# Causal attention of a graph and mixture-of-experts layer: values in four 32-column tiles, row sums from a running total on GpSimd, and residual rows made by ScalarE

**Profiler page.** The page is one execution under the profiler, slowest core; times in us unless marked ns, Lnnn a source line. Parts: engine busy times, 40 slices in busy tenths (PEclk is TensorE's granted clock), DMA queues, the critical chain, the costliest instruction groups (busy, mean ns, idle before and its releaser), DMA issues.

```text
span 995.4 us, 18494 instructions
## 1 busy us (share of the span) xinstructions
PE 843.3 (85%) x6268; PEld 520.6 (52%) x6268; DVE 716.8 (72%) x1523; ACT 546.8 (55%) x841; POOL 319.3 (32%) x368
## 2 busy tenths in 40 slices
PE   3669999999997678898598989989998991699990
PEld 2458888888886523343244333333342221588880
DVE  5889999999998974476376777768774124377773
ACT  2458888888886414463454344544456662366650
POOL 3410000000004701343234617351413524177672
PEclk9899999999999968799799999999999995799995
DMA  9203544635532359999200001000000000222215
GB/s 323 107 2 139 218 196 154 258 141 208 207 138 39 93 187 149 150 150 143 68 1 1 1 12 38 10 9 1 33 1 0 22 12 3 55 75 68 75 60 206
DMA packets 57621, 93.33 MB, mean 94 GB/s; under 512 B 4748, under 2 KB 49000, under 8 KB 53690
## 3 DMA queue, kind: packets, MB, share of 16 engines
q1 hardware_dynamic: 53754, 85.27, 32.9%
q0 software_dynamic: 3776, 6.88, 2.0%
HBM read 63.67 MB, written 24.27 MB: 88 GB/s over the span
## 4 chain that ended last, share of the span: by engine, by line
PE 39%; DVE 28%; issue 19%; POOL 7%; DMA 4%; ACT 2%; SPq 0%; DVEq 0%; POOLq 0%; ACTq 0%
PE ps L1548 13%; PE ps L1527 7%; DVE U L987 6%; PE ps L1692 5%; PE ps L1495 5%; DVE tmp L980 5%; DVE cm L1096 4%; POOL slot_outs L661 3%; DMA half_bytes<-in_w 2%; DVE U L910 2%; PE ps L1704 2%; POOL adj_bytes L562 1%; POOL U L554 1%; PE ps L1416 1%; POOL H L547 1%
## 5 line engine op out<-in xcount | busy, mean ns | idle before, releaser
L1096 DVE TENSOR_REDUCE cm<-ps 128x2 f32<-128x512 f32 (+1 forms) x364 | 224.5, 667 | 109.6 <-PE ps L1495 108.5
L792 ACT ACTIVATE tmp<-ps 128x1024 f32<-128x1024 f32 (+1 forms) x182 | 180.4, 993 | 217.2 <-PE ps L1527 178.4
L1548 PE MATMUL ps<-tmp,V 128*64 128x512 f32 (+1 forms) x728 | 198.0, 622 | 23.1 <-ACT tmp L792 19.0
L1416 PE MATMUL ps<-half_bytes 128*128 128x256 f16 x1014 | 139.6, 275 | 1.4 <-DVE half_bytes L952 1.4
L1429 PE MATMUL ps<-Qs,U 128*128 128x257 f16 x676 | 131.5, 274 | 3.0 <-DVE U L987 1.3
L1431 PE MATMUL ps<-Qs,U 128*128 128x129 f16 x676 | 122.3, 221 | 0.0
L1495 PE MATMUL ps<-Ks,Qs 128*128 128x256 f16 (+1 forms) x728 | 113.3, 279 | 7.0 <-DVE cm L1096 7.0
L714 ACT ACTIVATE tmp<-ps 128x512 f32<-128x512 f32 x169 | 100.9, 597 | 33.2 <-PE ps L1416 32.5
L980 DVE SCALAR_TENSOR_TENSOR tmp<-adj_bytes,tmp 128x512 f32<-128x512 int32 x169 | 115.2, 682 | 3.1 <-ACT tmp L714 2.7
L1527 PE MATMUL ps<-Qs,Ks 128*128 128x512 f16 (+1 forms) x364 | 114.8, 388 | 1.2 <-DVEq L1118 1.2
L987 DVE TENSOR_TENSOR U<-tmp,U 128x512 f16<-128x512 f32 x169 | 115.1, 681 | 0.1
(11 more groups left out here) (164 smaller groups left out, 1114.8 us busy)
## 6 DMA issues: line engine op xcount, KB each, us to landing
adj_bytes<-in_adj SPq DMA_DIRECT2D x26, 1664.0 KB, 10.0
slot_rows<-blank SPq DMA_DIRECT2D x6, 2405.0 KB, 42.6
half_bytes<-in_w SPq DMA_DIRECT2D x3, 1536.0 KB, 10.2
Qs<-slot_rows SPq DMA_DIRECT2D x33, 130.0 KB, 2.2
adj_bytes<-in_rope SPq DMA_DIRECT2D x1, 3328.0 KB, 11.6
Qs<-half_bytes SPq DMA_DIRECT2D x24, 64.0 KB, 2.0
slot_outs<-Qs POOLq DMA_INDIRECT x66, 2.6
X<-in_x SPq DMA_DIRECT2D x2, 512.0 KB, 7.5
```

The source lines that it names most:

```text
L792: act.activation(dst, pair, ACT.Exp, scale=SCALE).then_inc(e_ready, 1)
L1096: dve.tensor_reduce(cm[:, t, 2 * g:2 * g + 2, j:j + 1].rearrange("p h j -> p (h j)"), row_bank(a_seen)[:, 0:2 * keys].rearrange("p (h k) - ...
L1416: ins = pe.matmul(ps[:, m % GRING, w * BT:(w + 1) * BT], qa[:, 0, jt * P:(jt + 1) * P], ka[:, 1, i * BT:(i + 1) * BT], start=(k == 0), sto ...
L1548: ins = pe.matmul(dst, V[:, 2 * j + u, g, :], src, start=k == 0, stop=k == slots(i) - 1, skip_group_check=True)
```

**Starting point.**

- median of three runs: 996.56 us (993.39 to 999.08)
- profiled execution: 998.39 us, span 995.4 us
- PE busy: 843.3 us (85%)
- DVE busy: 716.8 us (72%)
- ACT busy: 546.8 us (55%)
- POOL busy: 319.3 us (32%)
- granted TensorE clock: 0.932 of full

**Computes.**

```python
x = x + graph_layer(layernorm(x), adj)          # 3327 x 3327 adjacency
u = layernorm(x)
h = rmsnorm(u, ln1_w)
q, k, v = h @ wq.T, h @ wk.T, h @ wv.T          # 4 query heads, 2 key/value heads, 32 wide; q, k rotated
att = softmax(causal(q @ k.T / sqrt(32)))       # k, v repeated for pairs of heads
y = (att @ v)                                   # heads side by side: 128 features
u = u + y @ wo.T
f = rmsnorm(u, ln2_w)
p = softmax(f @ router_w.T); two best experts, shares normalized
out = sum over the two of share * (silu(f @ w1.T) * (f @ w3.T)) @ w2.T
x = x + u + out
```

**Modification.** V loses its padding: each of the four heads gets a 32-column tile of the array and 256 columns of E. For blocks 2 to 12, POOL adds the tiles of E of all pairs but the last two of the block into a running total (1024 columns; two totals alternate); PE multiplies the total, and the two pairs left out, by ones for the sums, which so lie beside the values in the same rows. Blocks 0 and 1 use the ones for every pair. The ring of E has five buffers; a buffer comes free when the product with V and POOL's add (or the product with ones) have read it. At the end of a block DVE inverts the sums and multiplies the values by them, PE takes the normalized values through Wo with one matmul for each tile of tokens, and DVE adds the product to U. POOL's scaling and adding are gone; its weight splits start at pair 20 instead of 8, one for each pair, and its routing work is laid out pair by pair: three steps for a block, then one tile's scatters at every second pair. The U rows, made by DVE between the projections before, are made by ACT within the attention, two for each block.

```diff
-VM = 64
-VG = HD + 1
-EBUF = 4
+EBUF = 5
-        V = sb("V", [P, NT, NKV, VM], F32)
+        V = sb("V", [P, NT, NKV, HD], F32)
+        total = sb("total", [P, 1024], F32)
...
+        def added(i):
+            return 2 * i if i > 1 else 0
...
-            def attention_out(b):
-                pool.wait_ge(zr_ready, b + 1)
-                for g in range(NKV):
-                    pool.tensor_tensor(Z[:, g, :, :, 0:C], Z[:, g, :, :, 0:C],
-                                       zr[:, g, :, :].unsqueeze(3).to_broadcast([P, 2, 2, C]),
-                                       ALU.mult).then_inc(z_scaled, 1)
-                for g in range(NKV):
-                    for h in range(2):
...
-                        pool.tensor_tensor(U[:, 2 * b:2 * b + 2, :], U[:, 2 * b:2 * b + 2, :], Z[:, g, :, h, 0:C],
-                                           ALU.add).then_inc(out_step, 1)
+            def add_tile(i, k):
+                n = tile_number(i, k)
+                sum_ = totals[i % 2]
+                done = adds_up_to(i)
+                pool.wait_ge(e_ready, n + 1)
+                if k == 2:
+                    if i > 3:
+                        pool.wait_ge(e_summed, rounds_up_to(i - 1))
+                    pool.tensor_tensor(sum_, E[(n - 2) % EBUF], E[n % EBUF], ALU.add).then_inc(e_added, 1)
+                    part = sum_.rearrange("p (a q) -> p a q", q=BT)[:, :, P:BT]
+                    pool.wait_ge(e_added, done + 1)
+                    pool.tensor_tensor(part, part, E[(n - 1) % EBUF][:, 0:2 * BT].rearrange("p (a q) -> p a q", q=P),
+                                       ALU.add).then_inc(e_added, 1)
+                else:
+                    pool.wait_ge(e_added, done + k - 1)
+                    pool.tensor_tensor(sum_, sum_, E[n % EBUF], ALU.add).then_inc(e_added, 1)
...
+            for i in range(NB):
+                for k in range(slots(i)):
+                    if 2 <= k < added(i):
+                        add_tile(i, k)
+                    n = tile_number(i, k)
+                    if weight_of(n):
+                        low_half(n)
+                    routing_along(n)
...
             def exp_tile(i, k):
                 n = tile_number(i, k)
                 act.wait_ge(s_ready, n + 1)
-                wait(act, pv_done, n + 1 - EBUF)
+                if n >= EBUF:
+                    summed, taken = tile_read(n - EBUF)
+                    if summed:
+                        act.wait_ge(e_summed, summed)
+                    else:
+                        act.wait_ge(pv_done, n + 1 - EBUF)
+                        act.wait_ge(e_added, taken)
...
+            def u_rows(i):
+                act.wait_ge(u_ready, 1 if i < LAST else 2)
+                for t in range(2 * i, 2 * i + 2):
+                    act.activation(U[:, t, :], X1[:, t, :], ACT.Identity, scale=stat[:, 3, t:t + 1],
+                                   bias=stat[:, 6, t:t + 1]).then_inc(u_done, 1)
...
-            def shares_of(b):
-                dve.wait_ge(z_read, 2 * (b + 1))
-                dve.reciprocal(zr[:, :, :, :], Z[:, :, :, :, C]).then_inc(zr_ready, 1)
+            def normal_values(b):
+                dve.wait_ge(ot_ready, b + 1)
+                link(dve.reciprocal(OT[:, BT:2 * BT], OT[:, BT:2 * BT]))
+                dve.tensor_tensor(OT[:, 0:BT], OT[:, 0:BT], OT[:, BT:2 * BT], ALU.mult).then_inc(ot_normal, 1)
...
-                for g in range(NKV):
-                    dst = ps[VM * g:VM * g + VM, 6, :].rearrange("p (h q) -> p h q", h=2)
...
-                    ins = pe.matmul(dst, V[:, 2 * j + u, g, :], src, start=k == 0, stop=k == slots(i) - 1,
+                for h in range(NH):
+                    w = BT - q0
+                    ins = pe.matmul(ps[HD * h:HD * h + HD, 6, q0:BT], V[:, 2 * j + u, h // 2, :],
+                                    E[n % EBUF][:, h * w:(h + 1) * w], start=k == 0, stop=k == slots(i) - 1,
                                     skip_group_check=True)
...
+            def ones_by(src, q0, last):
+                w = BT - q0
+                for h in range(NH):
+                    ins = pe.matmul(ps[HD * h:HD * h + HD, 6, BT + q0:2 * BT], ones[:, 0:HD],
+                                    src[:, h * w:(h + 1) * w], start=False, stop=last, skip_group_check=True)
+                ins.then_inc(e_summed, 1)
+
+            def sums(i, k):
+                if k >= added(i):
+                    ones_by(E[tile_number(i, k) % EBUF], P if k == 1 else 0, added(i) == 0 and k == slots(i) - 1)
+                if added(i) and k == slots(i) - 1:
+                    pe.wait_ge(e_added, adds_up_to(i + 1))
+                    ones_by(totals[i % 2], 0, True)
```

More of the change, by code:

```diff
@@ L137, in graph_ffn_program @@
         Wr = cut(NE)
-        WoA = cut(2 * (C + 1)).rearrange("p (h c) -> p h c", h=2)
+        Wo = cut(C)
         ln1 = cut(1)
@@ L182, in graph_ffn_program @@
         H16 = Qs[:, :, :, :].rearrange("p b h t -> p (b h t)")[:, 0:NT * HW16].rearrange("p (t c) -> p t c", t=NT)
-        E = [tmp[:, 1024 * k:1024 * k + 1024] for k in range(EBUF)]
         h_bytes = H1[:, :, :].rearrange("p t c -> p (t c)")
-        Z = h_bytes[:, 2048:2048 + 8 * (C + 1)].rearrange("p (g t h c) -> p g t h c", g=NKV, t=2, h=2)
+        E = ([tmp[:, 1024 * k:1024 * k + 1024] for k in range(4)]
+             + [h_bytes[:, 1280:2304]])
+        totals = [total[:, :], h_bytes[:, 2304:3328]]
         sl = [tmp[:, 768 * k:768 * k + 768] for k in range(2)]
@@ L227, in graph_ffn_program @@
         dve_step = sem("dve_step")
-        zr_ready, z_scaled, out_step = sem("zr_ready"), sem("z_scaled"), sem("out_step")
+        e_added, e_summed, ot_normal, out_step = map(sem, ("e_added", "e_summed", "ot_normal", "out_step"))
         act_step = sem("act_step")
@@ L243, in graph_ffn_program @@
         x_kept, share_step, blend_step = sem("x_kept"), sem("share_step"), sem("blend_step")
-        stats_done, u_done = sem("stats_done"), sem("u_done")
+        stats_done, u_ready, u_done = sem("stats_done"), sem("u_ready"), sem("u_done")
         proj_done, v_done, rope_parts, rope_sum, qh_done, ql_done = map(sem, (
@@ L247, in graph_ffn_program @@
         a_ready, m_ready, negm_done = map(sem, ("a_ready", "m_ready", "negm_done"))
-        rows_read, z_ready, z_read = sem("rows_read"), sem("z_ready"), sem("z_read")
+        rows_read, z_ready = sem("rows_read"), sem("z_ready")
         s_ready, e_ready, pv_done, ot_ready = map(sem, ("s_ready", "e_ready", "pv_done", "ot_ready"))
@@ L311, in pair_number, with out_number, adds_up_to, rounds_up_to @@
         def pair_number(i, k):
-            return tile_number(i, k) + 2 * max(0, i - 1) + (min(k - 2, 2) if i > 0 and k > 2 else 0)
-        def out_number(b, t):
-            return pair_number(b + 1, 2 + t) + 1 if b + 1 < NB else tile_number(NB, 0) + 2 * LAST + t
+            return tile_number(i, k) + max(0, i - 1) + (1 if i > 0 and k > 3 else 0)
+        def out_number(b):
+            return pair_number(b + 1, 3) + 1 if b + 1 < NB else tile_number(NB, 0) + LAST
+        def added(i):
+            return 2 * i if i > 1 else 0
+        def adds_up_to(i):
+            return sum(max(0, added(b) - 1) for b in range(i))
+        def rounds_up_to(i):
+            return sum(slots(b) - added(b) + (1 if added(b) else 0) for b in range(i))
+        def tile_read(n):
+            i = next(i for i in range(NB) if n < tile_number(i + 1, 0))
+            k = n - tile_number(i, 0)
+            if k < added(i):
+                return None, adds_up_to(i) + (k if k > 2 else (1, 2, 1)[k])
+            return rounds_up_to(i) + k - added(i) + 1, None
         def score_banks(r):
             return ps[:, 2 + r % 2 * 2:4 + r % 2 * 2, :]
-        def out_slot(i):
-            return min(5, slots(i) - 1)
         def stats_slot(i):
-            return min(8, slots(i) - 1)
+            return min(4, slots(i) - 1)
         LAST = NB - 1
         AHEAD = 3
-        WEIGHTS_FROM = 8
+        WEIGHTS_FROM = 20
         def group_start(g):
@@ L540, in _, with low_half @@
                     rope_add(i)
-            def attention_out(b):
-                pool.wait_ge(zr_ready, b + 1)
-                for g in range(NKV):
-                    pool.tensor_tensor(Z[:, g, :, :, 0:C], Z[:, g, :, :, 0:C],
-                                       zr[:, g, :, :].unsqueeze(3).to_broadcast([P, 2, 2, C]),
-                                       ALU.mult).then_inc(z_scaled, 1)
-                for g in range(NKV):
-                    for h in range(2):
-                        pool.wait_ge(z_scaled, NKV * b + g + 1)
-                        wait(pool, out_step, NH * b + 2 * g + h)
-                        pool.tensor_tensor(U[:, 2 * b:2 * b + 2, :], U[:, 2 * b:2 * b + 2, :], Z[:, g, :, h, 0:C],
-                                           ALU.add).then_inc(out_step, 1)
-            def low_half(j):
-                n = WEIGHTS_FROM + j + (10 if j >= 2 * NE else 0)
-                _, full, high, low = weight_of(n)
```

(149 more changed lines are left out.)

7 lines of the change are left out of this document (removed).

**Forecast.** From pair 47 on POOL's work in order was to bound the kernel, losing some 35 us; gains of about 14, 5 and 4 us elsewhere left a loss of about 12 us: 1008 us, range 976 to 1036.

**After the run.** Slower: a run takes 7.7% more time than it did.

The changed kernel takes 1072.94 us (1071.81 to 1074.32), the kernel before, beside it, 997.26 us. The ratio is 1.0769, 95% interval 1.0743 to 1.0796: the change costs about 76 us.

What follows compares the result with a forecast made beforehand.

Steps and rivals of the forecast that it cites:

- Direction and main mechanism: Attention from pair 47: ACT may not refill E until POOL has added it, so POOL sets the pace; slower by over 0.5%: 0.60.
- most of the loss in the last block: Of some 35 us lost from pair 47 on, most falls in the last block, where PE alone needs 1.55 us a pair.
- the size of one add: POOL's 1024-column add into the running total: about 1.8 us by extrapolation, 1.9 us with the gap to the next.
- The prediction's sum: POOL's work in order from pair 47: 333 us and some 10 more where it runs dry, against about 307 us before.
- running dry: POOL left without work at times from pair 47 to the end of the last block: some 10 us.
- The smaller terms: Gains outside the main stretch: about 14 us in early pairs, 5 in the projections, 4 at the last block's end.
- the product with V, up to the next scores: PE in the attention: four tiles of half the columns cut it from 1.01 to about 0.65 us a pair.
- The way to the other side: POOL's long adds run at 1.5 us, so POOL hides behind PE and PE's gain shows: about 970 us.
- The range: Whole kernel: 976 to 1036 us around the forecast of 1008 us.

**Why the prediction was wrong, with the mechanism right.**

**The main cause.** The loss is the time of POOL's adds for the running total. POOL works in order, ACT may refill a buffer of exponentials only when POOL has added it, and so POOL's adds and routing became the pace. With the adds left out and POOL's waits for the other engines kept the kernel took 948.57 us; with the adds replaced by chains of tiny memsets that keep the buffers nearly as long (2.45 us in the place of 2.50) and leave DVE's steps short, 1077.53 us; with the adds themselves, 1081.67 us on the same chip as the memsets (before: 1006.8, 1006.0 and 1006.0 us). With the sums made by PE for every pair, all else as changed, it took 971.7 us, 0.966 of the kernel before.

**Direction and main mechanism: right.** The prediction said that POOL enters the loop through the ring of buffers and that from pair 47 of the 182 on, where the first group's routing starts, POOL's sum, not PE's, sets the time. The trace has it so: exponentials wait for the end of an add, POOL is busy 84 to 86% of two windows between pair 47 and the end, and PE falls from 93 to 95% there to 66 to 67%. The prediction put most of the loss in the last block; of the 106.9 us lost after pair 47 that block has 32 us, and the rest lies in the blocks before it.

**The step that failed: the size of one add.** The prediction put a 1024-column add at 1.8 us, 1.9 us with the gap, by extending a 256-column row (0.68 us) and a 512-column row (1.05 us). It takes 2.35 us, and adds that follow each other start 2.50 us apart. The 512-column row was the wrong one to extend: its second operand was one number spread over each row of values. The adds have two whole inputs, and of those the kernel before had a 512-column row as well, in the projections, at 1.27 us; the changed kernel's own 512-column add takes 1.31 us. That the spread operand is what makes the cheaper row cheap was not run by itself. The Trainium skill, "GPSIMD Engine Reference", section "3.1 Elementwise — side-by-side cycle accounting", has 4497 ns for an fp32 add of 2048 columns; half of that, an estimate of 2.25 us, is near the trace's 2.35 us.

**What POOL's time went to.** The prediction's sum from pair 47 to the end of the last block was 343 us: 211 for the adds, 122 for scatters, routing and weight splits, and 10 of running dry. Measured are 419.3 us. By the trace the adds with the short gaps behind them take 273 us, the other work 115 us, and POOL waits 32 us. So the size of the add is 62 of the 76 us that the sum was short. (The parts listed for the routing of a block add up to 9.2 us and not to 9.5; that works the other way.)

**The second step: running dry.** The waits are 32 us where the prediction had 10. Three of them, 11.7 us, lie at the start of a block, where POOL needs an exponential of the new block. Three more, 8.3 us, follow ACT's square roots, for which ACT itself waited 15.0 us for DVE. One of 2.8 us follows scores that came late from PE, after PE had waited 5.2 us for DVE's row maxima, and one scatter waits 4.4 us for DVE's slot numbers; the rest are short. The prediction had no path through DVE, whose steps with two inputs in SBUF now last as long as POOL's add under way. With memsets in the place of the adds ACT's wait for DVE was 2.5 us. Read so, the stretched steps of DVE cost some 15 us, an estimate from these waits (8.3, 2.8 and 4.4); no run isolates them.

**The smaller terms.** Up to pair 47 the change gains 26.9 us; the prediction gave 19, 5 in the projections and 14 in the early pairs. The first exponential of the attention starts 1.8 us earlier (351.68 against 353.47), so 25.1 us come from the early pairs. The prediction expected the product with V, up to the next scores, to fall from 1.01 to 0.65 us; it fell to 0.57 us. After the last block the change gains 3.9 us, predicted 4. Together: -26.9 + 106.9 - 3.9 = 76 us.

**The way to the other side.** Adds at 1.5 us were to give 970 us. No run had adds of that length. Two kernels in which POOL, in the place of each add, made a chain of tiny memsets, 2.05 and 2.45 us from chain to chain, took 1.025 and 1.070 of the kernel before. Carried on down that line, an estimate, 1.6 us would give 0.974, about 971 us, and the prediction's own 1.9 us would give 1.008, about 1005 us, near the 1008 us that it named. Without adds the kernel took 0.9433 of before, so PE's gain was there to be had.

**The range.** From the forecast to the ends of 976 and 1036 us is about 30 us, 0.3 us for each of 109 adds: room for adds 1.6 to 2.2 us apart. They were 2.50 us apart, and twice the 1.27 us of the 512-column row with two whole inputs, which was in the trace before, would have said so.

**What to carry to other kernels.**

Work that is moved to an idle engine but gives back a buffer of the main loop is no longer off the path: sum that engine's whole program in order over the stretch, and compare the sum with what the stretch takes now. Size the moved instruction from a row with the same operands (two whole inputs, not one and a spread number), for where it is repeated 109 times an error of 0.55 us is 60 us. Here PE, given column tiles that halve its product, did the sums itself in 0.55 us a pair, under a quarter of the add's 2.35 us. And when an experiment puts something else in the place of the suspect, compare the waits as well as the time: the memsets cost POOL 12.8 us in work and gaps of its own and saved it 18.5 us of waits, and the time alone shows only the difference.

**What the hardware showed that was not expected.**

DVE's instructions with two inputs in SBUF, begun during one of POOL's adds, lasted until it ended: a 48-column step took 2.05 us instead of 0.21, a 256-column product 1.50 us instead of 0.55, while the reductions of PSUM beside them kept their 0.68 us. Memsets on POOL, which only write, left the same steps at 0.21 us. The Trainium skill, "SBUF — State Buffer", section "Who interferes with whom", says that a DVE instruction with two SBUF inputs contends with a GpSimd instruction that reads SBUF, not with one that only writes it; the traces here agree, and add that it is DVE that waited: POOL's adds kept their 2.35 us. That the kernel with memsets was only 4.1 us faster (1077.53 against 1081.67 us) does not make the stretching cheap: the memsets lengthened POOL's own work by 12.8 us, and its waits for ACT and DVE shrank by 18.5 us.
